# Cross-attention denominators: four more additions by DMA in the last but one key block, two steps fewer with products with ones, and a weight load moved behind the first phase multiplication

## What was changed

Steps 485, 487, 493 and 495 are added by DMA, steps 502 and 503 (`g = 1`) by VectorE in place of TensorE's products with ones; `dsum` is read back at steps 492 and 501 of `sp` and folded at steps 497 and 503; head group 1's sum over `dacc` starts its bank by itself; `wo2`'s load waits for the first product of phases and amplitudes (`polar`).

```diff
-ON_PE = [i for i in range(STEPS - 12, STEPS) if i % 4 > 1]
-ON_DMA = [i for i in range(STEPS - 32) if i % 8 == 5]
-FOLDED = {488: 1, 498: 3}
+ON_PE = [i for i in range(STEPS - 8, STEPS) if i % 4 > 1]
+ON_DMA = sorted([i for i in range(STEPS - 16) if i % 8 == 5] + [487, 495])
+LANDED = {492: (1, 487), 501: (3, 495)}
+FOLDED = {497: 1, 503: 3}
...
-                if i in (482, 490):
-                    g = 1 if i == 482 else 3
-                    name, value = beside_sum(469 if g == 1 else 477)
+                if i in LANDED:
+                    g, last = LANDED[i]
+                    name, value = beside_sum(last)
                     e.wait_ge(S[name], value)
                     e.wait_ge(S["prj"], 4)
                     if g == 3:
-                        e.wait_ge(S["add"], added(488))
+                        e.wait_ge(S["add"], added(497) - 1)
                     e.dma_start(att.rearrange("p a n -> p (a n)"), dsum[1, g // 2]).then_inc(S["land"], 16)
...
             choose(e, "sp")
+            e.wait_ge(S["polar"], 1)
             e.dma_start(wo2[:], A["wo2"].rearrange("(k p) n -> p k n", p=128)).then_inc(S["wo2"], 16)
...
                 e.wait_ge(S["add"], added(256 * b + 240 + 4 * g + 3))
-                landed, alone = b == 0 and g % 2, b == 0 or g == 0
+                landed, alone = b == 0 and g % 2, b == 0 or g < 2
                 if b and alone:
                     e.wait_ge(S["klo"], 128)
+                    e.wait_ge(S["okr"], 4 + g)
```

## The computation

```python
x = x + xattn(layernorm(x), ctx, mask, Wq, Wk, Wv, Wo)
x = x + attn(layernorm(x), Wq_amp, Wk_amp, Wq_phi, Wk_phi, Wv, Wo, score_log_scale)
x = x + ffn(layernorm(x), w_router, w_fc, w_gate, w_proj)

# xattn: 16 heads of 32, scores over 8192 keys
scores = einsum('bhid,bhjd->bhij', q, k) * hd ** -0.5
attn = softmax(where(mask, scores, -max), axis=-1)   # exp(scores) / sum over the keys
out = einsum('bhij,bhjd->bhid', attn, v) @ Wo

# attn: output weights
out = einsum('bhqk,bhkd->bhqd', attn, v) @ Wo.T
```

## Baseline

| | before |
|---|---|
| median of 3 runs | 1902.35 us (1902.02 to 1904.92) |
| profiled execution: its time / its span | 1903.46 / 1900.7 us |
| busy, share of the span | PE 96%, DVE 83%, ACT 78%, POOL 5% |
| 1420 to 1440 us (steps before 502): PE / DVE / ACT busy | 19.33 / 19.58 / 17.34 of 20 us |
| 1440 to 1460 us (steps 502 to 508): PE / DVE / ACT busy | 16.37 / 16.84 / 14.12 of 20 us |
| 1480 to 1500 us (flag, branch, first projections): PE / DVE / ACT busy, granted clock | 17.20 / 9.76 / 8.28 of 20 us, 0.91 |
| load of `wo2` (1024 KB), issue to landing | 6.2 us |

### One profiled run, no edit

The page is one execution under the profiler, slowest core; times in us unless marked ns, Lnnn a source line. Parts: engine busy times, 40 slices in busy tenths (PEclk is TensorE's granted clock), DMA queues, the critical chain, the costliest instruction groups (busy, mean ns, idle before and its releaser), DMA issues.

```text
span 1900.7 us, 52502 instructions
## 1 busy us (share of the span) xinstructions
PE 1832.3 (96%) x22796; PEld 668.4 (35%) x22796; DVE 1583.9 (83%) x1470; ACT 1476.7 (78%) x1670; POOL 94.4 (5%) x117
## 2 busy tenths in 40 slices
PE   8999999999999999999999999999998989999895
PEld 4333333333333333333333333333332445556431
DVE  7688888888888889978888988888898488787655
ACT  3799998999999999879999999999987365655221
POOL 2000000000000000000000000000000000001103
PEclk9999999999999999999999999999999999999998
DMA  3134333343222333313323233222321000005785
GB/s 134 57 85 94 92 74 74 76 89 67 62 63 63 76 71 85 123 25 78 85 63 62 63 74 74 63 63 63 74 84 68 25 1 2 2 1 204 251 309 166
DMA packets 52954, 156.06 MB, mean 82 GB/s; under 512 B 4593, under 2 KB 20977, under 8 KB 44529
## 3 DMA queue, kind: packets, MB, share of 16 engines
q0 software_dynamic: 11200, 71.31, 19.2%
q1 hardware_dynamic: 41088, 80.54, 11.9%
q10 hardware_dynamic: 432, 0.79, 0.1%
HBM read 75.03 MB, written 77.59 MB: 80 GB/s over the span
## 4 chain that ended last, share of the span: by engine, by line
PE 50%; issue 36%; DVE 7%; DMA 3%; ACT 3%; POOL 2%; POOLq 0%; SPq 0%; DVEq 0%; ACTq 0%
PE ps L1220 12%; PE ps L1239 10%; PE ps L1100 7%; PE ps L1097 7%; PE ps L1326 3%; PE ps L1262 2%; PE ps L1367 2%; PE ps L1321 1%; DMA dsum<-pt 1%; PE ps L1287 1%; POOL dsum L1052 1%; PE ps L1205 1%; PE ps L1335 1%; ACT pt L1752 1%; PE ps L1382 1%
## 5 line engine op out<-in xcount | busy, mean ns | idle before, releaser
L1752 ACT ACTIVATE pt<-ps,bias 128x1024 f32<-128x1024 f32 x1024 | 1085.9, 1114 | 138.5 <-PE ps L1239 100.3
L1908 DVE TENSOR_TENSOR dacc<-dacc,pt 128x2048 f32<-128x2048 f32 x438 | 1001.1, 2286 | 98.2 <-ACT pt L1752 91.1
L1220 PE MATMUL ps<-pt,vt 128*32 128x512 f32 x4096 | 491.7, 598 | 1.2 <-DVE oacc L1921 0.8
L1239 PE MATMUL ps<-qst,kst 32*128 32x512 f16 x6144 | 422.8, 377 | 5.1 <-ACT pt L1752 4.9
L1100 PE MATMUL ps<-wsm 128*32 128x512 f16 x4608 | 272.3, 380 | 0.0
L1097 PE MATMUL ps<-wsm 128*32 128x512 f16 x4464 | 263.6, 380 | 0.7 <-DVE kst L1835 0.7
L1239 PEld LDWEIGHTS ps<-qst,kst 32*128 32x128 f16 x6144 | 112.7, 92 | 388.2 <-ACT pt L1752 211.0
L1220 PEld LDWEIGHTS ps<-pt,vt 128*32 128x32 f32 x4096 | 107.4, 109 | 264.9 <-issue 257.2
L1100 PEld LDWEIGHTS ps<-wsm 128*32 128x32 f16 x4608 | 110.5, 96 | 152.1 <-issue 53.8
L1097 PEld LDWEIGHTS ps<-wsm 128*32 128x32 f16 x4464 | 107.0, 96 | 148.5 <-issue 51.7
L1835 DVE SCALAR_TENSOR_TENSOR kst<-ps,kst 128x512 f16<-128x512 f32 x128 | 88.0, 689 | 48.1 <-ACT kst L1555 44.4
(11 more groups left out here) (238 smaller groups left out, 1211.2 us busy)
## 6 DMA issues: line engine op xcount, KB each, us to landing
dsum<-pt POOLq DMA_DIRECT2D x60, 1024.0 KB, 8.3
wsm<-in_ctx SPq DMA_DIRECT2D x31, 768.0 KB, 8.9
wx<-in_gate SPq DMA_DIRECT2D x10, 512.0 KB, 8.7
wx<-in_fc SPq DMA_DIRECT2D x10, 512.0 KB, 9.8
wx<-in_proj SPq DMA_DIRECT2D x10, 512.0 KB, 9.1
xbuf<-xn SPq DMA_DIRECT2D x16, 256.0 KB, 9.7
xn<-dsum SPq DMA_DIRECT2D x4, 1024.0 KB, 4.9
obuf<-oe SPq DMA_DIRECT2D x16, 256.0 KB, 4.2
```

The source lines that it names most:

```text
L1220: p = e.matmul(ps[32 * h:32 * h + 32, 6, :], vt[:, kb % 2, ch, c:c + 32], pt[:, (2 * i + h // 2) % RING, h % 2, :], start=ch == 0, stop=ch ...
L1239: p = e.matmul(ps[:, score_at(i, r), :], kst[32 * r:32 * r + 32, kb % 2, g, ki, ch * 128:ch * 128 + 128], qst[32 * r:32 * r + 32, b, g, qi ...
L1752: e.activation(pt[:, (2 * i + half) % RING], ps[:, at:at + 2, :], ACT.Exp, bias=bias[:, 4 * kb + ch:4 * kb + ch + 1], scale=SCORE).then_in ...
L1908: e.tensor_tensor(own_heads, own_heads, probs, ALU.add).then_inc(S["add"], 1)
```

## A guess before measuring

TensorE was taken as busy nearly all the time up to step 500, so only the loop's last ten steps and the branch counted: 0.5 + 0.3 - 2.5 = -1.7 us, giving 1900.6 us, range 1897.0 to 1904.0.

## On the chip

The edit hardly moved the run time (+0.2%).

| | before | changed |
|---|---|---|
| median, 20 runs each | 1902.24 us | 1906.20 us (1901.88 to 1907.89) |
| ratio to before, 95% interval | | 1.002 [1.0014, 1.0025] |
| profiled execution: its span | 1900.7 us | 1905.0 us |

What follows compares the result with a forecast made beforehand.

Steps and rivals of the forecast that it cites:

- A small stall of the ring: Loop's end, step 500: chained DMA additions, up to 7.9 us each, nearly fill the 17 us available; 0.3 us added.
- the way to the other side: Step 500: weight loads stretch chained additions to 11 us each, ScalarE stalls some 6 us, about 1906 us; slower given 0.12.
- the other two large terms of that sum: The loop's end from step 502, +0.5 us, and moving wo2's load behind the branch, -2.5 us.
- The saved products become a wait: From step 502: TensorE's saved group 1 products become waiting for VectorE, sums at about 1458.9 us; loop's end +0.5 us.
- Relief of VectorE gains only 0.7 us: Up to step 500: four additions off VectorE and a later fold gain only small waits, TensorE being busy; about 0.7 us.
- Behind the branch, -2.5 us for moving wo2's load: First ten microseconds behind the branch: moving the load returns most of TensorE's 2.02 us and some clock, -2.5 us.

## Looking back

### Why the prediction was wrong

The prediction was 1900.6 us, 1.7 us faster than before; measured were 1906.2 us, 4.0 us slower than the 1902.24 of before and outside its range of 1897.0 to 1904.0. The main cause is that the third of the four new additions by DMA ran beside 2 MB of weight loads: it took 12.7 us to land, the fourth could begin only behind it, and both came too late for the ring of exponentials. ScalarE stood still for 2.44 and 4.99 us for these two, after 1.30 us for the second addition, which landed ahead of the loads. The loop's end, from the scores of a step that the change does not touch, at about 1374 us, to the first projection behind the loop, grew by 8.66 us, from 99.68 to 108.34. With the two weight loads moved behind the last addition, and nothing else, the loop's end took 103.62 us and the kernel 1902.76 us, 3.4 us less. The second cause is VectorE's work ahead of head group 1's sum. With group 1's products given back to TensorE as well, the loop's end took 99.28 us and the kernel 1899.53 us. The two causes account for all of the lengthening.

- *A small stall of the ring, 0.3 us.* This step failed by its size. The prediction saw that two chained additions, up to 7.9 us each, nearly fill the 17 us that the ring allows, and that weight loads run beside them, and named 1906 us, with 6 us of stall, as the way to the other side. Then it priced the likely case at 0.3 us. The issue times were to be had from the profile of before: the two loads were issued at 1410.73 and 1411.17 us, right behind the read-back at 1410.31. The change moves that read-back behind the second addition, so the loads follow it and run into the third addition. In the changed kernel they were issued at 1413.50 and 1413.93, the third addition at 1418.37. TensorE came 4.72 us later for it: 108.34 with the loads there, 103.62 without. The chain by itself did nearly fit: with the loads moved, the third and fourth addition took 7.7 us each, and ScalarE waited 0.90 us in all for additions to land. That the measured time is near the 1906 us named is in part luck, as the other two large terms of that sum were off in opposite ways. It is not their queues that they share, as the prediction has it: the profile puts the additions on queue q0 and the loads on q1, and counts both as shares of the core's 16 DMA engines. The loads beside the addition took 9.1 and 16.2 us, where before they took 7.3 and 11.0. The Trainium skill, "DMA: Bandwidth & Descriptors", section "Queues, rings and completion order", says that each DMA engine takes turns, packet by packet, between the queues that have work for it. The traces agree in that both sides were slowed, the addition from 7.7 to 12.7 us; the turns themselves no row shows. Why the fourth addition, issued when both loads had landed, still took 9.2 us stays open.

- *The saved products become a wait, +0.5 us.* The direction was right and the size was not: the term measured 3.1 to 4.3 us. The prediction counted VectorE as caught up when the exponentials of step 502 came, and put group 1's sums at 1458.9 us on the time axis of the profile before; the backlog of 2 us that it named itself is not in that count. With the weight loads out of the way the sums came at 1460.36 in an execution that reached that untouched step 1.37 us earlier (1373.08 against 1374.45), which is 2.8 us later than counted. There the exponentials of step 502 were done at 1441.45 and VectorE began their addition at 1444.71. The first fold, moved to step 497, had put VectorE behind again: the profile shows waits of VectorE up to that fold at 1428.87 and none from there to 1460.36, and it was busy 9.90 of 10 us from 1430 to 1440 and again from 1440 to 1450 (9.89 and 8.25 before). So TensorE waited 6.30 us for group 1. It then worked at a granted clock of 0.66 from 1450 to 1460 us: the eight products behind the wait took 1.94 us and not 1.06. That clock was not in the sum at all. With the four DMA additions left out, and ScalarE's waits with them, the loop's end still took 102.75 us, 3.07 more than before; with the loads moved it took 103.62, and giving group 1's products back took off 4.34 of that. The later folds alone are not the cost: the kernel whose loop's end took 99.28 us still had them.

- *Relief of VectorE gains only 0.7 us.* The point that the four additions buy little was right, and it goes further. Without them VectorE waited for ScalarE at 1419.51 us anyway, since the first fold, which took VectorE 2.28 us at 1405.74 before, now comes later, and the loop's end was 0.87 us shorter than with them and the loads moved (102.75 against 103.62).

- *Behind the branch, -2.5 us for moving wo2's load.* The time came, -3.62 us from the flag's product to the second group of projections behind the branch, but not for that reason, and that the term's size was near is luck. Of the 3.62 us TensorE's gap of 2.02 is one part; 1.44 is the clock, the first eight products behind the branch taking 3.60 us in place of 5.04. The coincidence of wo2's landing with the end of two gaps was taken for a cause. With the load moved alone TensorE's gap stayed, 1.66 us, and the time was 0.9995 of before, an interval that holds 1. With fewer products with ones, without the four additions by DMA and with the load in its old place there was no gap, and that stretch took 10.90 us. In all four profiles with group 1's products with ones the gap is there (2.02, 1.66, 2.31, 1.99 us), in the four without them it is not, wherever the load stands. So it goes with TensorE's own program, shorter by these products. Why that moves the gap was not tried. In the DMA records of the four with the gap, a 16 KB transfer of the instruction queue (q8) begins 0.1 to 0.7 us ahead of it, and TensorE goes on 1.2 to 1.4 us after that transfer ends; this fits a wait for instructions and does not prove one. The Trainium skill, "Runtime: NRT & Kernel Launch", section "Instruction fetch mechanics", says that engines fetch their instructions in blocks and that a taken branch to one not yet there has to wait for it. VectorE's idle time for issue ahead of its first instruction behind the branch, 3.88 to 4.80 us in all eight profiles, leaves room for such a wait; as each engine also reads the flag there, the rows do not tell how much of it is one. VectorE's second gap, 2.15 us, stood in the profile of before alone, and what made it stays open.

### What to carry to other kernels

A transfer that frees a ring slot has a deadline: add up its own time beside the transfers that the same change moves next to it, from their issue times, and let bulk loads that nobody needs yet wait behind it. Ahead of moving work to a less busy engine, follow that engine's queue in order to the point where another waits for it; its share of busy time says nothing on that, and a wait of the matmul engine can cost its clock as well. That two events end together is only a hint that one causes the other; move one alone before counting on it.

### What the runs showed of the hardware

- After 6.30 us without a product, in the changed kernel with the two weight loads moved, TensorE's mean granted clock was 0.66 in the stretch from 1450 to 1460 us, towards the lower of its two levels (1.2 of 2.4 GHz), and eight products that took 1.06 us in the kernel before took 1.94. After 4.19 us without one, in the changed kernel, the stretch from 1440 to 1450 had 0.83.
- An addition of 1 MB by DMA into HBM took 7.5 to 8.7 us with no bulk load beside it (7.9 at most before, from 1330 to 1450 us; 8.5 at most with the loads moved) and 12.7 us beside two loads of 1 MB; the one behind that, issued 1.4 us after both loads had landed, took 9.2. Reading the same 1 MB back took 4.7 to 5.2 us.
- Group 1's products with ones taken off TensorE's program, far ahead of a branch, went with the loss of a gap of 1.66 to 2.31 us behind it: four profiles with them have the gap, four without them have none.
